# Feed-forward: GpSimd splits h ahead of the threshold subtraction, which waits for VectorE's one-hots

**Profiler page.** How to read it: one execution, slowest core, us unless ns; L and a number is a source line. 1 busy time by engine, 2 the same in 40 slices (tenths; PEclk the granted TensorE clock), 3 DMA queues, 4 the chain that set the end, 5 groups by cost and what they waited for, 6 DMA issues and landing times. The chain is left out here.

```text
span 2767.7 us, 87652 instructions
## 1 busy us (share of the span) xinstructions
PE 2523.7 (91%) x29840; PEld 2119.1 (77%) x29840; DVE 2221.6 (80%) x6508; ACT 1459.6 (53%) x2693; POOL 1663.9 (60%) x2374
## 2 busy tenths in 40 slices
PE   5769999999999998658999999979999999999997
PEld 4659999999999998325555555469999999999996
DVE  6768888888888887667777777568888888888885
ACT  4545555555555554116777777745555555555552
POOL 2247787778777786232222222167777877787774
PEclk9989999999999999889999999989999999999999
DMA  3000000000000000243333333100000000000002
GB/s 125 0 9 17 18 19 19 19 15 19 19 19 17 17 19 21 97 109 56 54 53 53 53 54 54 28 13 20 19 15 19 19 19 18 16 19 19 19 16 77
DMA packets 205554, 89.25 MB, mean 32 GB/s; under 512 B 145456, under 2 KB 187696, under 8 KB 204592
## 3 DMA queue, kind: packets, MB, share of 16 engines
q1 hardware_dynamic: 205488, 88.40, 14.4%
HBM read 21.24 MB, written 16.78 MB: 14 GB/s over the span
## 5 line engine op out<-in xcount | busy, mean ns | idle before, releaser
L270 PE MATMUL ps_g<-diag,onehot 128*128 128x64 f16 x8192 | 522.6, 246 | 25.3 <-PEq L1221 12.8
L270 PEld LDWEIGHTS ps_g<-diag,onehot 128*128 128x128 f16 x8192 | 477.4, 123 | 48.0 <-issue 45.8
L270 PE MATMUL ps_w<-h_parts,w_high 128*128 128x128 f16 x5120 | 485.4, 219 | 28.0 <-PEq L1197 28.0
L1123 ACT ACTIVATE act<-ps_w 128x512 f32<-128x512 f32 x640 | 380.3, 595 | 227.3 <-ACTq L1122 227.0
L270 PEld LDWEIGHTS ps_pv<-up_rows,hid 128*128 128x128 f32 x4096 | 477.0, 192 | 23.4 <-issue 5.9
L270 PE MATMUL ps_pv<-up_rows,hid 128*128 128x128 f32 x4096 | 478.4, 275 | 4.4 <-PEq L1231 4.1
L270 PE MATMUL ps_w<-h_parts,w_low 128*128 128x128 f16 x2560 | 456.9, 219 | 0.0
L637 DVE TENSOR_REDUCE row_max<-ps_sim 128x2 f32<-128x512 f32 x512 | 345.9, 690 | 131.8 <-DVEq L636 125.9
L270 PEld LDWEIGHTS ps_w<-h_parts,w_high 128*128 128x128 f16 x5120 | 393.7, 98 | 61.2 <-issue 49.4
L953 DVE TENSOR_TENSOR hid<-ps_g,act 128x512 f32<-128x512 f32 x512 | 341.0, 685 | 93.3 <-DVEq L948 93.2
L1156 ACT ACTIVATE w_parts_t<-weight_t 128x512 f16<-128x512 f32 x128 | 80.7, 630 | 622.7 <-ACTq L1155 622.7
(11 more groups left out here) (134 smaller groups left out, 4768.8 us busy)
## 6 DMA issues: line engine op xcount, KB each, us to landing
diag<-w_parts_t SPq DMA_DIRECT2D x512, 64.0 KB, 2.0
q_pad<-q_xt SPq DMA_DIRECT2D x256, 64.0 KB, 2.1
qkv_scratch<-qkv_sb SPq DMA_DIRECT2D x32, 384.0 KB, 2.5
rows<-qkv_scratch SPq DMA_DIRECT2D x32, 384.0 KB, 4.5
x_all<-in_x SPq DMA_DIRECT2D x4, 1024.0 KB, 10.7
out_x<-x_all SPq DMA_DIRECT2D x1, 4096.0 KB, 11.1
w_full<-in_down_t SPq DMA_DIRECT2D x1, 1024.0 KB, 6.3
up_rows<-in_up_rows SPq DMA_DIRECT2D x1, 1024.0 KB, 14.1
```

What stands on the lines that cost most here:

```text
L270: return pe.matmul(o, l, r, start=start, stop=stop)
L1123: return eng.activation(act[:, p, c:c + 4, :].rearrange("p c t -> p (c t)"), ps_w[:, b % 2, :], ACT.Silu)
```

**Old kernel.**

- median of 3 runs: 2774.34 us (2771.13 to 2776.07)
- the profiled execution: 2769.48 us, its span 2767.7 us
- granted TensorE clock, mean: 0.981 of full speed
- PE busy: 2523.7 us (91%)
- DVE busy: 2221.6 us (80%)
- POOL busy: 1663.9 us (60%)
- ACT busy: 1459.6 us (53%)

**Task.**

```python
def ffn(h, Wq, keys, down_embed, up_embed, Wg, Wu, Wd):      # h is layernorm(x)
    q = (h @ Wq.T).reshape(b, t, 2, HEADS, RDIM // 2).transpose(2, 0, 1, 3, 4)
    sim = einsum('pbthn,hkpn->pbthk', q, keys)
    sx, ix = top_k(sim[0], 8)
    sy, iy = top_k(sim[1], 8)
    all_scores = sx[..., :, None] + sy[..., None, :]          # 64 pairs of each head
    all_indices = ix[..., :, None] * NUM_KEYS + iy[..., None, :]
    scores, pk = top_k(all_scores.reshape(..., 64), 8)
    indices = take_along_axis(all_indices.reshape(..., 64), pk, -1)
    down, up = down_embed[indices], up_embed[indices]         # 2048 experts
    w = silu(einsum('btd,bthkd->bthk', h, down)) * softmax(scores)
    return silu(h @ Wg.T) * (h @ Wu.T) @ Wd.T + einsum('bthk,bthkd->btd', w, up)
```

**Modification.** GpSimd's subtraction that makes `over` leaves `scores_of` and becomes a function of its own, called after `split_h` and before `scale_scores`. It first waits for a new semaphore, `onehot_done`, which VectorE raises by a drain behind the comparison that makes the one-hots.

```diff
@@ ffn_dve, one_hots
                                   ALU.is_equal).then_inc(onehot_ready, 1)
+                dve.drain().then_inc(onehot_done, 1)
 
@@ ffn_pool, scores_of
                 pool.tensor_tensor(shifted[:, N_BEST:].rearrange("p (k h j) -> p k h j", k=LOW, h=HEADS),
                                    score[:, :, :, :], pairs(best[:, :, 0], False), ALU.subtract).then_inc(score_ready, 1)
+
+            def over_of(pool):
+
+                pool.wait_ge(onehot_done, 1)
+                pool.sem_inc(onehot_done, -1)
                 pool.tensor_tensor(over[:, :, :, :], score[:, :, :, :], pairs(best[:, :, TOP - 1], False), ALU.subtract)
 
@@ ffn_pool, step
                 scores_of(pool)
                 if not at(k, NT - 1):
                     split_h(pool, 1 - p)
+                over_of(pool)
                 scale_scores(pool)
```

More of the change, by code:

```diff
@@ L209, in build_program @@
         onehot_ready = sem("onehot_ready")
+        onehot_done = sem("onehot_done")
         diag_ready = sem("diag_ready")
```

**Predicted.** The prediction took VectorE, with nearly no slack in a feed-forward step repeated 128 times, as the bound. Only the added drain counted: 128 x 0.17 = 22 us on 2774, giving 2796 us, range 2778 to 2814.

**Effect.** Run time went up by 2.0%.

The changed kernel took 2828.62 us (median, 2828.24 to 2830.99) where the kernel before took 2773.53 us on the same chip: a ratio of 1.020, 95% interval 1.0183 to 1.0218. That is 55 us, or 55.09 / 128 = 0.43 us for each feed-forward step. The profiled execution took 2828.37 us, with a span of 2826.6 us and a mean granted clock of 0.982 of full speed (0.981 before), so the clock has no part in it.

The account below looks back on a forecast made before the run.

Parts of the forecast that it names:

- the price of the drain: VectorE, behind the one-hots: the added drain costs 0.16 to 0.20 us on the path, 128 x 0.17 = 22 us.
- VectorE's path has no slack there: Feed-forward step: VectorE has nearly no slack, so whatever delays its gating of bank 0 delays the step.
- GpSimd's part is free: GpSimd: splits held in place of `over`, `score_e` ending near 1910.8 instead of 1910.33, inside the slack; earlier h_parts gain nothing.
- The strongest way to the other side: One-hots stretched by `over` beside them shorten some 0.3 us, less the drain's 0.17: 17 us faster, 2757 us; chance faster 0.11.
- The prediction's own reading: One-hots on VectorE, issued at 1904.24, seem to have waited for GpSimd's previous instruction to end at 1905.26.

**Why the prediction was wrong.**

**The main cause of the outcome.** The drain that the change puts behind the one-hots' comparison delays VectorE's next instruction, the gating of bank 0 (the product of activations and spread weights from which `hid` is made, after which TensorE may refill the bank), by 0.43 us in a step, of which there are 128 (two of them, the first of each feed-forward, have no such gating): it used to begin 0.08 us ahead of the comparison's recorded end and now begins 0.35 us after it. A drain alone in that place, with GpSimd's order as before, took the kernel from 2773.05 to 2824.00 us; GpSimd's new order without the drain and the wait took 2773.61 us. The changed kernel takes 2828.62 us. Half of the delay is the drain itself; the other half is the two semaphore instructions behind it, which the drain keeps from being done while the comparison runs.

**The step that failed: the price of the drain.** The prediction took it as 0.16 to 0.20 us a step, 22 us in all, and put the semaphore instructions behind it at nothing. It cost 0.43 us, 55 us in all. The estimate came from the drain between the transposition and the one-hots, where the gap is 0.08 us, the drain raises no semaphore and nothing but the next instruction follows it. Here two semaphore instructions follow it, the waits for `act_ready` and `g_ready` with their decrements. Without the drain VectorE's queue works them off while the comparison runs, for nothing: the gating began 0.08 us ahead of the comparison's recorded end. With the drain the queue stands still for as long as the comparison runs (the drain's row there has a median of 3160 ns), so they come after it and their time is added. The parts, each from a run:

| what is on the path of a step | us | shown by |
|---|---|---|
| the drain itself, with its signal | 0.21 | waits put ahead of the drain: gap 0.13, was -0.08 |
| two semaphore instructions behind it | 0.22 | the same run against the change: gap 0.13 to 0.35 |
| sum | 0.43 | 128 x 0.43 = 55 us; measured 55 us |

With the two waits ahead of the drain the kernel took 2801.37 us, close to the 2796 that was predicted: the estimate of 0.17 us was nearly right for a drain with nothing behind it, and 0.04 us short for one that raises a semaphore. Four more semaphore instructions behind the drain took it to 2875.30 us, 47 us more, 0.095 us each by the gap.

The Trainium skill, "Perfetto Trace Analysis", sections "DVE / Act Engine Instruction (TENSOR_ADD, Activation, etc)" and "Sequencer-only Instruction (DRAIN, etc)", says that a sequencer is free for the next instruction once it has handed an engine instruction to the queue, and that the profile of an instruction that the sequencer handles itself leaves out its wait and its signalling. By that rule, the trace agrees: the semaphore instructions are recorded with 21 ns each, and by the widths of the gaps each takes about 100 ns.

**The trace of before had the price.** Two places in one step of that trace, timeline of DVE:

```profile
1901.94 0.17 DVE L902 TENSOR_TENSOR cand<-top 128x16 f32<-128x16 f32 x1
1902.23 0.42 DVE L905 MAX8 best<-cand 128x8 f32<-128x20 f32 x4
...
1910.25 0.69 DVE L953 TENSOR_TENSOR hid<-ps_g,act 128x512 f32<-128x512 f32 x1 [0.20 <-DVEq L948]
1911.29 0.69 DVE L970 SCALAR_TENSOR_TENSOR weight<-over,score_e 128x512 f32<-128x512 f32 x1 [0.34 <-DVEq L969]
```

Between the first two stands a drain that raises a semaphore and nothing else: 1902.23 - 1902.11 = 0.12 us. Between the last two stand such a drain, an increment, and a wait with its decrement, so two semaphore instructions: 1911.29 - 1910.94 = 0.35 us, though `score_e` had been ready since 1910.33; it is 0.34 or 0.35 us in all 126 such places. These are the gaps behind the one-hots: 0.13 us with the waits ahead of the drain, 0.35 us in the changed kernel. Had the drain with two semaphore instructions been taken as the pattern, the sum would have been 0.35 + 0.08 = 0.43 us a step, and 2774 + 55 = 2829 us.

**That VectorE's path has no slack there: right.** The prediction said that whatever delays the gating delays the step. Four kernels had a drain behind the one-hots: one with the two waits ahead of it, one with a bare drain and GpSimd as before, the changed kernel, and one with four more semaphore instructions behind it. The gap grew in them by 0.21, 0.40, 0.43 and 0.81 us against before, which times 128 is 27, 51, 55 and 104 us; the kernels took 28, 51, 55 and 102 us more. Within 2 us nothing is absorbed and nothing is added. TensorE, which refills the bank that the gating frees, shows the other side: its idle time there rose from 0.26 to 0.73 us in the step that was looked at.

**That GpSimd's part is free: right.** The prediction said that the splits would be held in the place of `over` while the one-hots are made, that `score_e` would come a little later but in time, and that nothing waits for the earlier h_parts. The first split went from 0.42 to 2.03 us and ended with the one-hots; `over` went from 3.21 to 1.15 us; `score_e` ended 1.11 us before its use; and the new order alone changed the time by a ratio of 1.0001 (0.9991 to 1.0010). GpSimd's busy time fell from 1663.9 to 1636.8 us to no effect, since that time was spent held up and is off the path.

The Trainium skill, "GPSIMD Engine Reference", section "Key points", names contention between GpSimd and VectorE instructions with two SBUF inputs, as the one-hots' comparison is. By that rule, the trace agrees, and shows its form here: the GpSimd instruction issued beside the one-hots, whichever it is, is recorded as long as the one-hots still run plus at most its own normal time (`over`, 1.16 us by itself, ends 1.02 us after them; the split, 0.42 us by itself, 0.28 us after them).

**The strongest way to the other side: did not happen.** It was that the one-hots are stretched by `over` beside them and would shorten with the small splits there, to 2757 us. Their median was 3159 ns with `over` beside them and 3163 ns with the splits, in the kernel with the new order alone.

The prediction's own reading, that the one-hots wait at their start for the end of GpSimd's instruction ahead of `over` (the subtraction that makes `shifted`), is borne out. In 124 of the 128 steps of the kernel before they end 2.13 to 2.16 us after that instruction does, though they start at different times beside it and are recorded with 3.03 to 3.29 us. In the first two steps of each feed-forward they start ahead of both subtractions into `shifted`, and there they take 2.29 us, while GpSimd's instruction beside them is the one that is held (timeline of DVE, then POOL, before):

```profile
175.34 2.29 DVE L915 TENSOR_TENSOR onehot<-key_no,y_pair_t 128x4096 f16<-128x4096 f16 x1
```

```profile
175.36 2.37 POOL L1066 TENSOR_TENSOR shifted<-best 128x32 f32<-128x32 f32 x1 [0.24 <-POOLq L1065]
177.69 1.15 POOL L1068 TENSOR_TENSOR shifted<-score,best 128x512 f32<-128x512 f32 x1
```

So the GpSimd instruction that costs VectorE time is the one ahead of `over`, by an estimate from these rows 3.16 - 2.29 = 0.87 us a step, and the change leaves it where it was. No run moves it.

**What to carry to other kernels.**

Price a drain together with what stands behind it: it stops the engine's queue, so every wait, decrement and increment between it and the next instruction comes onto the path, while without it the long instruction ahead hid them here. Look in the trace for a drain with the same number of semaphore instructions behind it and take that gap, not the shortest one. Where a drain behind a long instruction is needed, put the waits of the next instruction ahead of it: here that gave back 27 of 55 us. Last, an instruction that is recorded long because another engine holds it up gives nothing back when it is moved, if it is off the path and its place is taken by the next one.

**What was not expected of the hardware.**

A semaphore instruction of VectorE's queue is recorded with 21 ns but takes about 0.1 us when nothing hides it (0.095 us each for four increments and decrements, 0.11 us each for two waits with decrement). A wait and the decrement behind it show up as a single one. A drain that also raises a semaphore seems to cost 0.03 to 0.04 us more than a bare one: the gaps behind the one-hots are 0.35 and 0.32 us (2828.62 and 2824.00 us, though in the first of these GpSimd also waits for the semaphore), and in the kernel before the gap is 0.12 us behind a drain that raises one and 0.08 us behind the bare one ahead of the one-hots. In these two places the cost of the drain does not grow with the instruction that it waits for: 0.13 us behind 3.14 us of one-hots, 0.12 us behind the 0.17 us addition.
